# Pass one and pass two of two local attentions on separate halves of TensorE's rows

**Profile.** The page is one execution under the profiler, slowest core; times in us unless marked ns, Lnnn a source line. Parts: engine busy times, 40 slices in busy tenths (PEclk is TensorE's granted clock), DMA queues, the critical chain, the costliest instruction groups (busy, mean ns, idle before and its releaser), DMA issues. The chain is left out here.

```text
span 2152.9 us, 42219 instructions
## 1 busy us (share of the span) xinstructions
PE 1550.3 (72%) x11456; PEld 917.3 (43%) x11472; DVE 1149.8 (53%) x3365; ACT 873.4 (41%) x1849; POOL 894.5 (42%) x1434
## 2 busy tenths in 40 slices
PE   3964899999787227876167999988598796029774
PEld 1332455555333014544034666644365463025543
DVE  5555777777546691110646777737587404771110
ACT  2534566666544142111153666646254232043110
POOL 3532344444244036877014555530244010047775
PEclk9977999999898658888588999977799898559887
DMA  1007011111002002333262111105332002003333
GB/s 50 0 5 264 25 38 38 38 42 33 1 10 66 13 1 67 60 60 45 55 234 54 46 45 51 47 2 183 99 115 73 10 0 79 0 28 63 60 60 65
DMA packets 131099, 119.73 MB, mean 56 GB/s; under 512 B 16499, under 2 KB 118264, under 8 KB 130986
## 3 DMA queue, kind: packets, MB, share of 16 engines
q1 hardware_dynamic: 108490, 102.00, 15.2%
q0 software_dynamic: 22528, 16.79, 5.8%
HBM read 63.31 MB, written 56.62 MB: 56 GB/s over the span
## 5 line engine op out<-in xcount | busy, mean ns | idle before, releaser
L1575 DVE TENSOR_REDUCE attw_minus_max<-attw_banks 128x1 f32<-128x384 f32 (+1 forms) x512 | 222.3, 485 | 68.6 <-PE attw_banks L1387 62.3
L1540 ACT ACTIVATE attw_weights<-attw_banks 128x384 f32<-128x384 f32 (+1 forms) x512 | 196.1, 435 | 92.3 <-PE attw_banks L1403 92.1
L1347 POOL TENSOR_SCALAR_AFFINE_SELECT attw_weights<-attw_weights 128x256 f32<-128x256 f32 x384 | 149.8, 406 | 191.0 <-ACT attw_weights L1540 190.3
L1575 DVE TENSOR_REDUCE two_minus_max<-two_banks 128x2 f32<-128x512 f32 (+1 forms) x256 | 154.7, 622 | 80.4 <-PE two_banks L1387 72.2
L1347 POOL TENSOR_SCALAR_AFFINE_SELECT two_weights<-two_weights 128x512 f32<-128x512 f32 x224 | 137.3, 634 | 140.0 <-ACT two_weights L1540 140.0
L1381 PE MATMUL attw_banks<-attw_k_rows,attw_q_rows 112*128 112x384 bf16 (+1 forms) x512 | 156.4, 306 | 37.4 <-DMA attw_k_rows<-k_stack 32.1
L1540 ACT ACTIVATE two_weights<-two_banks 128x512 f32<-128x512 f32 (+1 forms) x256 | 138.2, 541 | 88.1 <-PE two_banks L1403 87.2
L1403 PE MATMUL attw_banks<-attw_q_rows,attw_k_rows 118*128 118x384 bf16 (+1 forms) x512 | 154.2, 305 | 7.5 <-DMA attw_q_rows<-attw_max_rows 4.5
L1381 PE MATMUL two_banks<-two_k_rows,two_q_rows 112*128 112x256 bf16 (+1 forms) x512 | 93.3, 264 | 24.9 <-DMA two_k_rows<-k_stack 23.6
L846 POOL DMA_INDIRECT acc_rows<-ffn1m_y,ffn1m_ids_added x64 | 100.3, 1567 | 21.9 <-issue 19.4
L846 POOL DMA_INDIRECT acc_rows<-ffn0m_y,ffn0m_ids_added x64 | 100.0, 1562 | 22.0 <-issue 19.1
(11 more groups left out here) (532 smaller groups left out, 3693.7 us busy)
## 6 DMA issues: line engine op xcount, KB each, us to landing
two_q_rows<-q_stack SPq DMA_DIRECT2D x128, 96.0 KB, 2.2
two_k_rows<-k_stack SPq DMA_DIRECT2D x128, 96.0 KB, 2.3
attw_q_rows<-q_stack SPq DMA_DIRECT2D x64, 96.0 KB, 2.2
attw_k_rows<-k_stack SPq DMA_DIRECT2D x64, 96.0 KB, 2.2
q_stack<-two_parts SPq DMA_DIRECT2D x16, 384.0 KB, 2.6
k_stack<-two_parts SPq DMA_DIRECT2D x16, 384.0 KB, 3.0
acc_rows<-all_x SPq DMA_DIRECT2D x2, 2048.0 KB, 9.3
ffn0m_w<-in_F SPq DMA_DIRECT2D x16, 256.0 KB, 3.1
```

The source lines that it names most:

```text
L1347: ins = pool.affine_select(out=o, in_=o, compare_op=ALU.is_ge, fill=0.0, base=base, pattern=[[0, per2], [over_q, P]], channel_multiplier=o ...
L1540: act.activation(pt[:, (g * U2 + n) % NB, hh * per1 * w:(hh + 1) * per1 * w] .rearrange("p (h w) -> p h w", w=w), src, ACT.Exp, scale=SCAL ...
L1575: dve.tensor_reduce(nmax[:, g % 2, i, at:at + per1], ps[:, (g * U1 + n) % 3, :].rearrange("p (m w) -> p m w", w=W)[:, :, 0:w], AXX, ALU.ma ...
```

**Old kernel.**

| what | value |
|---|---|
| median of 3 runs | 2156.47 us |
| lowest, highest | 2155.01, 2170.05 us |
| span of the profiled execution | 2152.9 us |
| TensorE busy, share | 1550.3 us, 72% |
| VectorE busy, share | 1149.8 us, 53% |
| ScalarE busy, share | 873.4 us, 41% |
| GpSimd busy, share | 894.5 us, 42% |
| mean granted TensorE clock | 0.849 |
| first matmul of pass one to last of pass two, attw | 209.8 to 561.2 us |
| the same, two4 | 1138.5 to 1424.9 us |

**Task.**

```python
# first attention: |distance| <= 128, both sides
attn = jnp.einsum('bhqd,bhkd->bhqk', q, k) * SCALE
band = jnp.abs(idx[:, None] - idx[None, :]) <= WINDOW
attn = jax.nn.softmax(jnp.where(band[None, None], attn, -jnp.inf), axis=-1)
out = jnp.einsum('bhqk,bhkd->bhqd', attn, v)
...
# second attention, causal: a query of a block of 128 sees its last 128 keys
band = (s >= r + 1) & (s <= r + W)
scores = jnp.where(mask[None, None], scores, jnp.float32(-1e+30))
attn = jax.nn.softmax(scores, axis=-1)
out = jnp.einsum('bhnrs,bhnse->bhnre', attn, vc)
```

**Change tried.** The rows of one head of a pair stand on partitions 0 to 47 and the other's on 64 to 111, each with its three rows of the maximum right behind it, and k holds no zeros. A pass-two matmul of one half is followed by the pass-one matmuls of the other half. Where a block has a neighbour on each side that it needs, pass one is four matmuls of 32 queries, each over only the 288 (causal: 160) keys that these reach, and the mask is one matmul over the first and last 32 columns. In the first attention the split of the maxima goes from VectorE to GpSimd. The zeroing of q and k at the start is gone, so the loads wait for nothing; the hardware loops over the sequences are unrolled; the constants get the two edge tiles.

```diff
+                for name, first, last, heads in (("edge_both", "col_ge", "col_le", 1), ("edge_causal", "col_gt", "col_le", 2)):
+                    for r in range(0, P, 32):
+                        own = slice(r, r + 32)
+                        for m in range(heads):
+                            step(pool.tensor_copy(C[name][own, m, 0, :], C[first][own, 0, own]))
+                            step(pool.tensor_copy(C[name][own, m, 1, :], C[last][own, 0, own]))
...
+    MAX_ROW = ROWS
+    BOTH = (0, 64)
...
+    REACH = 160 if causal else 288
...
+        skewed = (False, True, True, True)
...
+        skewed = (False, True, True, False)
+
+
+    pairs1 = [(i, (0, 1)) for i in range(4)] if causal else [(i, (pr,)) for i in range(4) for pr in range(2)]
+    pairs2 = [(k, (0, 1)) for k in range(4)] if causal else [(k, (pr,)) for k in range(4) for pr in range(2)]
+    edge = C["edge_causal" if causal else "edge_both"]
     with Stage(nc, name) as st:
         ps = st.banks()
-        qs = st.sb("q_rows", [P, 4, 1, 2, SEQ], BF16)
-        ks = st.sb("k_rows", [P, 4, 2, 2, SEQ], BF16)
-        ones = st.sb("ones", [3, 2 * SEQ], BF16)
+        qs = st.sb("q_rows", [P, 4, 2, SEQ], BF16)
+        ks = st.sb("k_rows", [P, 4, 2, SEQ], BF16)
...
+        def split(eng, q):
+
+            step = Chain(eng, s_chain, q * 3)
+            m, r, part = nmax[:, q % 2, :, :], nrest[:, q % 2, :, :], nparts[:, q % 2, :, :, :]
+            eng.wait_ge(s_max, (q + 1) * U1)
+            if q >= 2:
+                eng.wait_ge(s_nt, q - 1)
+            step(eng.tensor_copy(part[:, :, :, 0], m))
+            step(eng.tensor_tensor(r, m, part[:, :, :, 0], ALU.subtract))
+            step(eng.tensor_copy(part[:, :, :, 1], r))
+            eng.tensor_tensor(part[:, :, :, 2], r, part[:, :, :, 1], ALU.subtract).then_inc(s_split, 1)
...
-                sp.wait_ge(s_ones, 4)
+                        sp.dma_start(qs[BOTH[hh] + MAX_ROW:BOTH[hh] + MAX_ROW + 3, q % 4, prl, :],
+                                     nrow[3 * hl:3 * hl + 3, q % 2, :]).then_inc(s_mrow, 16)
+                    sp.wait_ge(s_mrow, q * 64 + 64)
+
                 for g in range(4):
                     load(0, g)
-
+                sp.wait_ge(s_ones, 1)
                 for hh in range(2):
-                    sp.dma_start(ks[MAX_ROW + 3 * hh:MAX_ROW + 3 * hh + 3, :, hh, :, :]
-                                 .rearrange("r g p n -> r g (p n)"), spread(ones[:, :], 4, 1))\
-                        .then_inc(s_one_rows, 16)
-                max_rows(0, 0)
-                with sp.Fori(0, nb - 1) as b:
-                    body(b, False)
-                body(nb - 1, True)
+                    sp.dma_start(ks[BOTH[hh] + MAX_ROW:BOTH[hh] + MAX_ROW + 3, :, :, :].rearrange("r g p n -> r (g p n)"),
+                                 ones[:, :]).then_inc(s_one_rows, 16)
+                max_rows(0)
+                for q in range(NQ):
+                    if q + 1 < NQ:
+                        max_rows(q + 1)
+                    if q + 4 < NQ:
+                        sp.wait_ge(s_p2, (q + 1) * U2 * 2)
+                        load(q // 4 + 1, q % 4)
 
             @block.gpsimd
...
                 pool.memset(ones[:, :], 1.0).then_inc(s_ones, 1)
-                pool.memset(ks[:, 0:2, :, :, :], 0.0).then_inc(s_ones, 1)
                 pool.memset(vs[:, :, :, :, :], 0.0).then_inc(s_vz, 1)
...
+                if not causal:
+                    split(pool, 0)
+                pool.wait_ge(s_vz, 1)
+                for q in range(2):
+                    copy_values(q)
+                for q in range(NQ):
+                    if q + 2 < NQ:
+
+                        if q >= 2:
+                            pool.wait_ge(s_pv, (q - 1) * 4)
+                        copy_values(q + 2)
                     for n in range(U2):
-                        k, heads = units2[n]
-                        pool.wait_ge(s_exp, (q * U2 + n + 1) * 2)
-                        pool.sem_inc(s_seen, 1)
-                        w = len(queries[k]) * P
-                        for i, mask in queries[k]:
-                            if mask:
-                                base, over_q, over_k = kept[mask]
-                                at = (i - queries[k][0][0]) * P
-                                o = pt[:, (g * U2 + n) % NB, 0:per2 * w].rearrange("p (h w) -> p h w", w=w)\
-                                    [:, :, at:at + P]
-                                ins = pool.affine_select(out=o, in_=o, compare_op=ALU.is_ge, fill=0.0, base=base,
-                                                         pattern=[[0, per2], [over_q, P]],
-                                                         channel_multiplier=over_k)
-                        ins.then_inc(s_sel, 1)
-
-                pool.wait_ge(s_vz, 1)
-                for g in range(2):
-                    copy_values(0, g)
-                group(0, 0)
-                with pool.Fori(0, nb - 1) as b:
-                    for g in (1, 2, 3):
-                        group(b, g)
-                    group(b + 1, 0)
-                for g in (1, 2, 3):
-                    group(nb - 1, g)
+                        select(q, n)
+                        if n == 0 and q + 1 < NQ and not causal:
+                            split(pool, q + 1)
...
-                def pass1(b, q, g, n):
-
-                    i, heads = units1[n]
-                    if n == 0:
-                        pe.wait_ge(s_load[g], b * 64 + 64)
-                    j = g * U1 + n
-                    used = q * U1 + n + 1 - uses_since(j, 4 * U1)
-                    if not (isinstance(q, int) and used <= 0):
-                        pe.wait_ge(s_max, used)
-                    bank = ps[:, j % 3, :]
+                turn_free = None
+
+                def take_turn(sem, value):
+
+                    nonlocal turn_free
+                    if turn_free:
+                        pe.wait_ge(*turn_free)
+                    turn_free = (sem, value)
+
+                def pass1(q, m, r, parts):
+
+                    i, prls = pairs1[m]
+                    g, u, hh = q % 4, q * U1 + 2 * m + r, 1 - r
+                    rows = slice(BOTH[hh], BOTH[hh] + ROWS)
+                    bank = ps[:, u % 3, :]
                     k0, k1 = keys[i][0][0], keys[i][-1][0] + 1
-                    for m, (hh, prl) in enumerate(heads):
-                        pe.matmul(bank[:, m * W:m * W + (k1 - k0) * P], qs[0:MAX_ROW, g, 0, prl, i * P:(i + 1) * P],
-                                  ks[0:MAX_ROW, g, hh, prl, k0 * P:k1 * P], start=(m == 0), stop=False,
-                                  skip_group_check=True)
-                    masked = [(k, mask) for k, mask in keys[i] if mask]
-                    for k, mask in masked:
-                        o = bank.rearrange("p (m w) -> p m w", w=W)[:, :, (k - k0) * P:(k - k0 + 1) * P]
-                        mm = pe.matmul(o, C["ident_bf"][:, :], C[mask][:, 0:per1, :], start=False, stop=False,
+                    if 0 in parts:
+                        if m == 0 and r == 0:
+                            pe.wait_ge(s_load[g], (q // 4 + 1) * 64)
+                        if u >= 3:
+                            pe.wait_ge(s_max, u - 2)
+                    for j in parts:
+                        if skewed[i]:
+                            for c in range(0, P, 32):
+                                pe.matmul(bank[c:c + 32, j * W:j * W + REACH],
+                                          qs[rows, g, prls[j], i * P + c:i * P + c + 32],
+                                          ks[rows, g, prls[j], i * P + c - P:i * P + c - P + REACH],
+                                          start=(j == 0), stop=False, skip_group_check=True,
+                                          tile_position=(BOTH[hh], c))
+                        else:
+                            pe.matmul(bank[:, j * W:j * W + (k1 - k0) * P], qs[rows, g, prls[j], i * P:(i + 1) * P],
+                                      ks[rows, g, prls[j], k0 * P:k1 * P], start=(j == 0), stop=False,
+                                      skip_group_check=True)
+                    if parts[-1] < per1 - 1:
+                        return
+                    if skewed[i]:
+                        o = bank.rearrange("p (m x s) -> p m x s", m=per1, x=2)[:, :, :, 0:32]
+                        mm = pe.matmul(o, C["ident_bf"][:, :], edge[:, :, :, :], start=False, stop=False,
                                        skip_group_check=True)
+                    else:
+                        for k, mask in keys[i]:
+                            if mask:
+                                o = bank.rearrange("p (m w) -> p m w", w=W)[:, :, (k - k0) * P:(k - k0 + 1) * P]
+                                mm = pe.matmul(o, C["ident_bf"][:, :], C[mask][:, 0:per1, :], start=False,
+                                               stop=False, skip_group_check=True)
                     mm.then_inc(s_p1, 1)
 
```

(236 more changed lines are left out.)

130 lines of the change are left out of this document (43 added, 87 removed).

**Predicted.** TensorE was taken to bound both local attentions; savings of 55 + 40 + 10 - 5 = 100 us, cut to 90 for stalls between passes, gave 2066 us, range 1995 to 2120.

**Outcome.** The edit cost 17.3% of the run time.

| what | before | after |
|---|---|---|
| median | 2159.86 us (4 runs) | 2531.86 us (4 runs) |
| ratio, 95% interval | 1 | 1.173 (1.168 to 1.178) |
| span of the profiled execution | 2152.9 us | 2532.4 us |
| mean granted TensorE clock | 0.849 | 0.693 |
| attw, first pass-one to last pass-two matmul | 351.6 us | 555.1 us |

The kernel became 17% slower. The two attentions are longer by 203.5 and 182.0 us, 385.5 together; everything else is 6 us shorter. Parts 1 and 2 of the page of after show it at once: the matmul row is busy 9 tenths and more in almost every slice of both attentions, and the clock row reads 5 and 6 there, where the kernel before had mostly 9.

What follows compares the result with a forecast made beforehand.

Steps and rivals of the forecast that it cites:

- What bounds the kernel: Both local attentions: TensorE bounds them, busy 303.67 of 313.00 us in the first, 37.96 of 40.00 in the causal one.
- If row halves overlap as well, a unit falls to about 0.25 us; if not, to 0.35: Middle units of the first attention, 0.45 us before; for causal ones, 0.67 before, it claimed about 0.35 or 0.47.
- savings of 55 and 40 us: First and causal attention: groups falling from about 9.8 to 8.0 us and from about 8.5 to 7.2 us.
- The strongest way to be slower: TensorE granted clock 0.75, row halves not overlapping, unrolled code adding fetches: 2180 us; slower by over 1% had chance 0.04.
- 9.6 us a group: In the slower case, TensorE's remaining 7.2 us a group become 9.6 at a granted clock of 0.75.
- The small terms: Loads no longer waiting for memsets, 5 us saved in each attention; 24 chained edge copies costing about 5 us.
- The copies of the constants: The 24 chained copies for the edges, claimed to cost about 5 us.
- The loads ahead of pass one: Start of a stage: loads no longer wait for the memsets, a guessed 5 us saved in each attention.

**Why the prediction was wrong.**

I forecast 2066 us, faster; it became 2531.86, slower by 17%. The main cause is that TensorE's granted clock fell from 0.98 to 0.58 in the first attention and to 0.50 in the causal one (means from first to last matmul; 1.00 is 2.4 GHz, 0.50 is 1.2). Priced at full clock from a kernel with added filler, the two attentions of the changed kernel would take about 377 and 302 us, and some 30 us more with their starts and ends; they took 555 and 469, and 352 and 287 before. So by this estimate the clock is some 315 to 345 of the 385 us that they lost, and about 40 to 70 us is work that became longer by itself.

A unit is pass two, pass one and the mask of one head (in the causal attention of two heads), the piece of work that TensorE repeats.

- What bounds the kernel: right. TensorE bound both attentions before and after, and the loss is all its own.
- "If row halves overlap as well, a unit falls to about 0.25 us; if not, to 0.35": this is the step that failed. The forecast priced a unit of the first attention by its columns at full clock and took savings of 55 and 40 us from it, at 8.0 and 7.2 us for a group of four heads. The groups took 17.3 and 14.6 us (555.1 and 468.6 over 32). The unit took 0.64 us at 2.4 GHz and 0.95 at 1.2, and 0.45 before. Row halves do overlap, started within 0.01 us, but only between matmuls of one array shape. The sum had no term for a change of shape, 0.10 to 0.13 us each, three in a unit of the first attention and five in a causal one (pass two and four narrow matmuls twice, then the mask), and it left the clock where it was. The narrow pass one next to a wide pass two is therefore never beside it. The gap was there to be read in the trace before, from the mask at 400.47 to the values at 400.62, for 0.05 us of columns.
- "The strongest way to be slower" named the clock, at 0.75 and 2180 us: right in its kind, wrong in size and in its chance, 0.04. It took 0.75 from a stretch at the start of a stage with TensorE busy 59% of the time; that is a mean of the two levels (0.57 from 205 to 215 us, 1.00 from 215 to 225). Its own figure, 9.6 us a group, is not even longer than the 9.8 of before, so the clock term alone did not give 2180. In the changed kernel TensorE is shown busy all the time and gets 0.50: a matmul's row counts as busy until its modelled end, over gaps in which nothing streams. And the height of the matmuls most likely counts, which no row of before could tell: with four matmuls of zeros of half height added to each unit with a narrow pass one the clock stayed at 0.50 to 0.55 (2743.08 us), with the same at full height it came to 1.00, if late (2484.44 us, faster than the changed kernel in spite of the added work). A kernel of half-height matmuls with no change of shape inside a unit (and most of the masks left out) reached 1.00 too, but only some 90 and 100 us into the two attentions, where the kernels of full height needed under 30.
- The two parts together were not the sum of the two. Against 2147.31 us for the kernel with neither, row halves alone took 2193.36 and the narrow pass one alone 2194.51 us, both at 1.00 for most of the attentions; together 2531.86. Four changes of shape in a causal unit of full height (the narrow pass one alone) left the clock at 1.00, and so did half height with two changes in a unit (the halves alone), if late; half height with three and five did not.
- The small terms held. The copies of the constants delay the first matmul of the program by 6.5 us (30.67 to 37.12; forecast 5). The loads ahead of pass one gained some 2 to 4 us back in the first attention (forecast 5): its first matmul came 2.4 us later than before, not 6.5, and in the two kernels with both heads stacked on 112 rows again, where the loads wait for the zeroing, it came at 214.3 and 214.8 us, against 212.1 in the changed one. What is left of the change without halves and narrow matmuls (the split on GpSimd, the unrolled code, the waits) is worth 15.7 us in the first attention, 351.6 to 335.9, and nothing in the causal one, 286.6 to 288.5; of the forecast gain it is the largest part that the runs found.

The Trainium skill, "TensorE: Matmul & The Clock Gate", Part 1, says that a monitor sets the array's clock, 1.2 or 2.4 GHz, by how busy TensorE has recently been. The traces agree on the two levels and that what TensorE does decides; busy, as the profile draws it, is not the measure, as 200.00 us of 200.00 at 0.50 shows.

**What to carry to other kernels.**

Price a matmul by the start of the next one, and count changes of the array's shape in the loop: here each costs 0.10 to 0.13 us, as much as 240 to 310 columns at 2.4 GHz, so that packing paid only where neighbours in the stream had the same shape on different rows. Saving columns on a TensorE that runs at full clock can also lose what keeps the clock: ask what the engine does in the time won. Gaps at half height got 1.2 GHz here, and twice the time for all that streams. Test two savings apart and together; here two changes that cost 2% each cost 18% as a pair.

**What the runs showed of the hardware.**

- Matmuls of 64-by-128 shape on different row halves start within 0.01 us and stream together, at 1.2 GHz (506.15 and 506.15) and at 2.4 (503.36 and 503.37, both through 384 columns by the mask at 503.63).
- The gap at a change of shape is nearly the same at 1.2 and 2.4 GHz (0.10 and 0.11 us after pass two, 0.13 and 0.11 after pass one, 0.11 and 0.11 after the mask).
- How long TensorE takes to get from 0.50 to 1.00 depends on the stream. In the first attention, with a first matmul at 210 to 215 us, the kernels of full height were at 1.00 from about 235 us on, the half-height one with one shape in a unit from about 300, the one with halves and no narrow matmuls from about 315, the one with full-height filler from about 340. In the causal attention the one with halves and no narrow matmuls took only about 25 us, and the one with full-height filler some 310.
- The changed kernel did not stand still at 0.50 in the first attention: it rose to 0.75 (310 to 350 us) and to 0.95 (530 to 550) and fell back each time.
- Matmuls of zeros count for the clock: the full-height filler moved only zeros.
